# A 32-batch graph network with two residual normalisations: row sums of squares by 32x32 block transposes, and a new order of the steps

## The diff under test

The sum of squares is made in another way. VectorE transposes each 32x32 block of the folded squares and adds within blocks of 32, which leaves 4 partial sums for each half and partition; these 8 numbers are split into high and low parts (ScalarE and VectorE) and TensorE multiplies the 16 columns by a matrix that adds the partitions equal modulo 32. VectorE masks 16 numbers and adds them. The low part of the fold on GpSimd, the 256-column products and the diagonals go. The second normalisation takes its row sum from the residual's instruction and its centred squares from ScalarE, in place of VectorE's statistics and their aggregation. The order within the steps of TensorE, ScalarE and VectorE changes, and with it that of the first and the last batches; three small matrices are built at the start.

```diff
+QUAD = 32
+QUADS = P // QUAD
...
-        fold_h, fold_l = ring("fold_h", [P, N], F32R), ring("fold_l", [P, N], F32R)
-        ssq_diag = ring("ssq_diag", [P, T, P])
+
+        fold_t = ring("fold_t", [P, N])
+        part = ring("part", [P, T, QUADS])
+        part_hl = ring("part_hl", [P, T, 2, QUADS], F32R)
+        picked = ring("picked", [P, T, 2, QUADS])
+        same_row, row_of_32, own_quad = sb("same_row", [P, P], F32R), sb("row_of_32", [P, QUAD]), sb("own_quad", [P, QUADS])
         r2 = ring("r2", [P, T, D])
         x2 = ring("x2", [P, T, D])
 
+        sum2, neg_mean2, sq_sum2 = ring("sum2", [P, T]), ring("neg_mean2", [P, T]), ring("sq_sum2", [P, T])
+        centred_sq = ring("centred_sq", [P, T, D])
...
+        ps_sums = ps_ssq[:, 0, 0:T * 2 * QUADS]
...
             def sum_squares(b):
 
-                if b.bank_reused:
-                    pe.wait_ge(ssq_halves, 2 * b.b)
-
-                pe.wait_ge(fold_l_ready, b.b + 1)
-                nc.tensor.matmul(ps_ssq[:, 0], ones[:, 0:P], fold_h[b.slot][:], start=True, stop=False)
-                nc.tensor.matmul(ps_ssq[:, 0], ones[:, 0:P], fold_l[b.slot][:], start=False, stop=True).then_inc(sum_done, 1)
+                if b.first:
+                    pe.wait_ge(same_row_ready, 1)
+                else:
+                    pe.wait_ge(ssq_ready, b.b)
+                pe.wait_ge(part_l_ready, b.b + 1)
+                nc.tensor.matmul(ps_sums, same_row[:], part_hl[b.slot][:].rearrange("p t h q -> p (t h q)"),
+                                 start=True, stop=True).then_inc(sum_done, 1)
...
             def step(b0, b1, b2, b3):
 
                 y_product(b0)
-                sum_squares(b3)
                 vr_product(b2)
                 x1_transpose(b1)
+                sum_squares(b3)
                 h_product(b0)
...
-            def fold_hi(b):
-                act.wait_ge(fold_ready, b.b + 1)
+            def part_hi(b):
+                act.wait_ge(part_ready, b.b + 1)
                 if b.slot_reused:
                     act.wait_ge(sum_done, b.b - RING + 1)
-                nc.scalar.copy(fold_h[b.slot][:], fold[b.slot][:]).then_inc(fold_h_ready, 1)
+                nc.scalar.copy(part_hl[b.slot][:, :, 0], part[b.slot][:]).then_inc(part_h_ready, 1)
 
             def row_norm(b):
-                act.wait_ge(ssq_halves, 2 * b.b + 2)
+                act.wait_ge(ssq_ready, b.b + 1)
                 nc.scalar.activation(norm[b.slot][:], ssq[b.slot][:], ACT.Sqrt).then_inc(norm_ready, 1)
 
+            def centred_squares_2(b):
+                act.wait_ge(neg_mean2_ready, b.b + 1)
+                for t in range(T):
+                    nc.scalar.activation(centred_sq[b.slot][:, t], r2[b.slot][:, t], ACT.Square,
+                                         bias=neg_mean2[b.slot][:, t:t + 1],
+                                         accum_out=sq_sum2[b.slot][:, t:t + 1]).then_inc(sq_sum2_ready, 1)
+
             def std_2(b):
 
-                act.wait_ge(mv2_ready, 2 * b.b + 2)
+                act.wait_ge(sq_sum2_ready, 2 * b.b + 2)
+                nc.scalar.activation(std2[b.slot][:], sq_sum2[b.slot][:], ACT.Sqrt, bias=eps[:, 0:1],
+                                     scale=1.0 / D).then_inc(std2_ready, 1)
+
+            def std_2_of_variance(b):
+
+                act.wait_ge(mv2_ready, 2 * (b.b - (B - 3)) + 2)
                 nc.scalar.activation(std2[b.slot][:], mv2[b.slot][:, :, 1], ACT.Sqrt,
                                      bias=eps[:, 0:1]).then_inc(std2_ready, 1)
 
             def step(b_next, b0, b1, b2, b3, b4):
                 y_hi(b0)
-                row_norm(b3)
+                part_hi(b3)
                 std_2(b4)
                 if b_next:
                     x_hi(b_next)
                 x1T_hi(b1)
+                row_norm(b3)
+                s_hi(b2)
                 v_hi(b2)
-                s_hi(b2)
                 square(b2)
                 g_hi(b1)
-                fold_hi(b2)
+                centred_squares_2(b3)
                 std_1(b0)
                 layernorm_1(b0)
...
-            def pick_sums(b):
+            def transpose_blocks(b):
+                dve.wait_ge(fold_ready, b.b + 1)
+                nc.vector.transpose(fold_t[b.slot][:], fold[b.slot][:]).then_inc(fold_t_ready, 1)
+
+            def sum_blocks(b):
+                dve.wait_ge(fold_t_ready, b.b + 1)
+                nc.vector.tensor_reduce(part[b.slot][:].rearrange("p t q -> p (t q)"),
+                                        fold_t[b.slot][:].rearrange("p (q m) -> p q m", m=QUAD),
+                                        AXIS.X, ALU.add).then_inc(part_ready, 1)
+
+            def part_lo(b):
+                dve.wait_ge(part_h_ready, b.b + 1)
+                if b.slot_reused:
+                    dve.wait_ge(sum_done, b.b - RING + 1)
+                lo_part(part_hl[b.slot][:, :, 1], part[b.slot][:], part_hl[b.slot][:, :, 0]).then_inc(part_l_ready, 1)
+
+            def pick_quads(b):
 
                 dve.wait_ge(sum_done, b.b + 1)
-                for t in range(T):
-                    nc.vector.tensor_tensor_reduce(out=ssq_diag[b.slot][:, t], in0=ps_ssq[:, 0, t * P:(t + 1) * P],
-                                                   in1=ident[:], scale=1.0, scalar=0.0, op0=ALU.mult, op1=ALU.add,
-                                                   accum_out=ssq[b.slot][:, t:t + 1]).then_inc(ssq_halves, 1)
+                nc.vector.tensor_tensor(picked[b.slot][:].rearrange("p t h q -> p (t h) q"),
+                                        ps_sums.rearrange("p (k q) -> p k q", q=QUADS),
+                                        own_quad[:].unsqueeze(1).to_broadcast([P, T * 2, QUADS]),
+                                        ALU.mult).then_inc(picked_ready, 1)
+
+            def add_quads(b):
+                dve.wait_ge(picked_ready, b.b + 1)
+                nc.vector.tensor_reduce(ssq[b.slot][:], picked[b.slot][:].rearrange("p t h q -> p t (h q)"),
+                                        AXIS.X, ALU.add).then_inc(ssq_ready, 1)
...
-            def residual_2_half(b, t):
+            def residual_2_half(b, t, row_sum=None):
                 nc.vector.scalar_tensor_tensor(r2[b.slot][:, t], o_half(b, t)[:, t], inv_norm[b.slot][:, t:t + 1],
-                                               x1[b.slot][:, t], ALU.mult, ALU.add).then_inc(r2_halves, 1)
+                                               x1[b.slot][:, t], ALU.mult, ALU.add, row_sum).then_inc(r2_halves, 1)
...
+            def mean_2(b):
+                dve.wait_ge(r2_halves, 2 * b.b + 2)
+                nc.vector.tensor_scalar(neg_mean2[b.slot][:], sum2[b.slot][:], -1.0 / D, None,
+                                        ALU.mult).then_inc(neg_mean2_ready, 1)
...
             def shift_2(b):
+                dve.wait_ge(rstd2_ready, b.b + 1)
+                nc.vector.tensor_tensor(shift2[b.slot][:], neg_mean2[b.slot][:], rstd2[b.slot][:],
+                                        ALU.mult).then_inc(shift2_ready, 1)
...
             def step(b0, b1, b2, b3, b4):
-                statistics_2(b4)
-                dve.wait_ge(st2_halves, 2 * b4.b + 2)
-                pick_sums(b3)
-                variance_2(b4)
+                transpose_blocks(b3)
+                sum_blocks(b3)
                 y_lo(b0)
+                part_lo(b3)
+                scale_2(b4)
+                shift_2(b4)
+                weigh(b2)
+                pick_quads(b3)
+                add_quads(b3)
+                x1T_lo(b1)
                 invert_norm(b3)
                 residual_2(b3)
-                scale_2(b4)
-                weigh(b2)
-                x1T_lo(b1)
                 v_lo(b2)
+                mean_2(b3)
                 residual_1(b0)
                 statistics_1(b0)
                 dve.wait_ge(st1_halves, 2 * b0.b + 2)
-                shift_2(b4)
+                g_lo(b1)
                 variance_1(b0)
-                g_lo(b1)
                 scale_and_shift_1(b0)
...
+            dve.wait_ge(ident_ready, 1)
+            nc.vector.tensor_reduce(row_of_32[:], ident[:].rearrange("p (q m) -> p m q", m=QUAD),
+                                    AXIS.X, ALU.add).then_inc(row_of_32_ready, 1)
+            nc.vector.tensor_reduce(own_quad[:], ident[:].rearrange("p (q m) -> p q m", m=QUAD),
+                                    AXIS.X, ALU.add).then_inc(own_quad_ready, 1)
+            dve.wait_ge(row_of_32_ready, 1)
+            nc.vector.tensor_copy(same_row[:].rearrange("p (q m) -> p q m", m=QUAD),
+                                  row_of_32[:].unsqueeze(1).to_broadcast([P, QUADS, QUAD])).then_inc(same_row_ready, 1)
+            dve.wait_ge(own_quad_ready, 1)
...
-            def fold_lo(b):
-                pool.wait_ge(fold_h_ready, b.b + 1)
-                if b.slot_reused:
-                    pool.wait_ge(sum_done, b.b - RING + 1)
-                nc.gpsimd.tensor_tensor(fold_l[b.slot][:], fold[b.slot][:], fold_h[b.slot][:].bitcast(F32),
```

(146 more changed lines are left out.)

## What the kernel has to compute

```python
y   = adj @ x[b];  h = y @ W + bias
x1  = layernorm(x[b] + h)                     # over features
q, k, v = x1 @ Wq.T, x1 @ Wk.T, x1 @ Wv.T
rel = adj.T * (q @ k.T)                       # 256 x 256
rel = rel / norm(rel, axis=rows' columns)     # one norm per row
out[b] = layernorm(x1 + rel @ v)
```

## Baseline

| | before |
|---|---|
| median of 3 runs | 311.97 us (311.27 to 313.16) |
| profiled execution, its own time | 312.35 us |
| its span | 310.2 us |
| TensorE matmul / weight load busy | 301.8 us (97%) / 283.5 us (91%) |
| VectorE busy | 255.9 us (82%) |
| GpSimd busy | 198.7 us (64%) |
| ScalarE busy | 190.4 us (61%) |
| chain that ended last | TensorE 89%, VectorE 5%, ScalarE 3% |
| granted TensorE clock | 0.997 of full |

### One profiled run, no edit

How to read it: one execution, slowest core, us unless ns; L and a number is a source line. 1 busy time by engine, 2 the same in 40 slices (tenths; PEclk the granted TensorE clock), 3 DMA queues, 4 the chain that set the end, 5 groups by cost and what they waited for, 6 DMA issues and landing times.

```text
span 310.2 us, 7343 instructions
## 1 busy us (share of the span) xinstructions
PE 301.8 (97%) x2172; PEld 283.5 (91%) x2172; DVE 255.9 (82%) x869; ACT 190.4 (61%) x422; POOL 198.7 (64%) x225
## 2 busy tenths in 40 slices
PE   7999999999999999999999999999999999999993
PEld 6899899999999999999999999999999999999892
DVE  2986688888888888888888888888888888888896
ACT  3466556665765665665666576566567566656561
POOL 2535566768666767776676867676776667686543
PEclk9999999999999999999999999999999999999998
DMA  6520002211022211012222011212101211200013
GB/s 194 162 69 3 0 1 70 68 69 41 31 68 70 70 68 52 26 57 68 68 68 67 35 33 68 68 68 68 45 34 57 68 68 68 68 34 2 35 61 110
DMA packets 10639, 18.41 MB, mean 59 GB/s; under 512 B 1152, under 2 KB 2304, under 8 KB 10624
## 3 DMA queue, kind: packets, MB, share of 16 engines
q1 hardware_dynamic: 10336, 17.96, 17.7%
q10 hardware_dynamic: 288, 0.26, 0.2%
HBM read 9.83 MB, written 8.39 MB: 59 GB/s over the span
## 4 chain that ended last, share of the span: by engine, by line
PE 89%; DVE 5%; ACT 3%; issue 2%; POOL 1%; DVEq 0%; POOLq 0%
PE ps_o L271 13%; PE ps_vr L326 9%; PE ps_vr L324 9%; PE ps_vr L330 9%; PE ps_h L249 5%; PE ps_h L257 5%; PE ps_h L253 5%; PE ps_g L253 5%; PE ps_g L257 5%; PE ps_g L249 5%; PE ps_y L253 4%; PE ps_x1T L279 4%; PE ps_y L249 4%; PE ps_y L257 4%; PE ps_ssq L349 1%
## 5 line engine op out<-in xcount | busy, mean ns | idle before, releaser
L974 POOL TENSOR_TENSOR s_l<-s,s_h 128x512 fp32r<-128x512 f32 x31 | 40.3, 1299 | 64.2 <-ACT s_h L546 64.2
L950 POOL TENSOR_TENSOR x_l<-x_in,x_h 128x512 fp32r<-128x512 f32 x30 | 38.7, 1290 | 19.0 <-ACT x_h L493 15.8
L513 ACT ACTIVATE x<-r,shift,rstd 128x256 f32<-128x256 f32 x63 | 34.5, 595 | 20.3 <-DVE shift L705 19.5
L522 ACT CAST x1T_h<-ps_x1T 128x512 fp32r<-128x512 f32 x32 | 18.8, 587 | 45.2 <-PE ps_x1T L279 45.2
L956 POOL TENSOR_TENSOR xb<-x_in,bias_in 128x512 f32<-128x512 f32 x32 | 41.7, 1305 | 4.4 <-DMA bias_in<-in_L_gnn_bias_dram 2.5
L324 PE MATMUL ps_vr<-vg_h,x1T_h 128*128 128x512 f32 x120 | 37.2, 391 | 0.0
L326 PE MATMUL ps_vr<-vg_h,x1T_l 128*128 128x512 f32 x120 | 37.2, 391 | 0.0
L330 PE MATMUL ps_vr<-vg_l,x1T_h 128*128 128x512 f32 x120 | 37.1, 390 | 0.0
L967 POOL TENSOR_SCALAR x<-r,rstd,shift 128x256 f32<-128x256 f32 x62 | 34.1, 561 | 1.8 <-DVE shift L780 1.7
L988 POOL TENSOR_TENSOR fold_l<-fold,fold_h 128x256 fp32r<-128x256 f32 x30 | 22.2, 739 | 16.3 <-ACT fold_h L556 16.3
L674 DVE TENSOR_TENSOR x1T_l<-ps_x1T,x1T_h 128x512 fp32r<-128x512 f32 x32 | 22.1, 692 | 11.4 <-ACT x1T_h L522 11.4
(11 more groups left out here) (184 smaller groups left out, 879.2 us busy)
## 6 DMA issues: line engine op xcount, KB each, us to landing
x_in<-in_x_dram SPq DMA_DIRECT2D x32, 256.0 KB, 2.7
out_dram<-x SPq DMA_DIRECT2D x31, 256.0 KB, 2.0
w_in<-in_L_gnn_weight_dram SPq DMA_DIRECT2D x1, 256.0 KB, 3.6
wq_in<-in_L_gnn_Wq_dram SPq DMA_DIRECT2D x1, 256.0 KB, 3.9
wk_in<-in_L_gnn_Wk_dram SPq DMA_DIRECT2D x1, 256.0 KB, 4.0
wv_in<-in_L_gnn_Wv_dram SPq DMA_DIRECT2D x1, 256.0 KB, 4.9
adj_in<-in_adj_dram ACTq DMA_DIRECT2D x1, 128.0 KB, 2.4
adj_in<-in_adj_dram SPq DMA_DIRECT2D x1, 128.0 KB, 2.9
```

Source lines behind the costliest of these rows:

```text
L513: last = nc.scalar.activation(x1[b.slot][:, t], r[b.slot][:, t], ACT.Identity, bias=shift1[b.slot][:, t:t + 1], scale=rstd1[b.slot][:, t:t ...
L950: nc.gpsimd.tensor_tensor(x_l[b.slot][:], x_in[b.slot][:], x_h[b.slot][:].bitcast(F32), ALU.subtract).then_inc(x_l_ready, 1)
L974: nc.gpsimd.tensor_tensor(s_l[b.slot][:], s[b.slot][:], s_h[b.slot][:].bitcast(F32), ALU.subtract).then_inc(s_l_ready, 1)
```

## Expected

The prediction took TensorE to bound the kernel wherever the change acts. It took 4.2 us off 312.0 and added 0.3 for new waits, giving 308.1 us, range 305.5 to 313.5.

## On the chip

The kernel now needs 9.5% more time.

The changed kernel takes 341.69 us (median of four runs, 341.32 to 342.21) against 311.75 us for the kernel before on the same chip: 1.095 times as long, with a 95% interval of 1.092 to 1.099. The prediction was 308.1 us, in a range of 305.5 to 313.5.

The account below looks back on a forecast made before the run.

Parts of the forecast that it names:

- TensorE bounds the kernel: Steady step of 9.16 us: TensorE always busy, so only what leaves it shortens the step, unless another engine's order limits.
- Two products go and one of 16 columns stays: TensorE's sum of squares: 0.23 us replaced by 0.06 to 0.12, gaining 0.11 to 0.17 us a step, 3.3 to 5.1 overall.
- the 4.2 us of the sum: Whole kernel: the gain subtracted from 312.0 us for TensorE's shorter work over the 30 products of the trace.
- The rest: Work on VectorE and ScalarE: off the path if the order holds, VectorE near 7.9 us of about 9.0, ScalarE about 7.
- The sum of busy time: VectorE's step: 7.91 us, losing 1.4, gaining two instructions of 0.42 each and 0.7 of tiny operations, put near 7.9.
- new waits: Whole kernel: small new waits were allowed 0.3 us, added to the forecast time.
- Five tiny operations on VectorE: VectorE's step: some five added tiny operations, estimated at 0.7 us together.
- the strongest way to slower: Loop of VectorE and ScalarE: at 9.3 us instead of 9.0, 28 steps cost 4 us more, 316 us; slower overall 0.17.
- ScalarE's squares ahead of the first normalisation: ScalarE's order: squares standing before the first normalisation, given as part of why the two-engine loop might reach 9.3 us.
- The small matrices at the start: Kernel start: building them should fit in the wait for the first load.

## Afterwards

### Why the prediction was wrong

The main cause first. The change left TensorE less to do, and made another loop the limit: VectorE's instructions in their fixed order, ScalarE's square root in the middle, then ScalarE's first normalisation and the high part of y, and back to VectorE. That loop takes 10.11 us a step in the changed kernel, where the step before was 9.16 us. Two things make it so long, and both were shown by runs. With two tiny VectorE instructions (the second normalisation's negative mean and shift, two columns each) rewritten in one-column form, so that they no longer wait for the GpSimd instruction beside them, the kernel went from 341.7 to 322.4 us and the step to 9.51 us. With VectorE's order at the end of the step also as before, it went to 311.4 us and the step to 9.08 us. So 0.60 us of the step of 10.11 went with the stalls and 0.43 with the order. Both sizes are borne out by other figures. In three steps in the middle of the changed kernel the negative mean took 0.62, 0.55 and 0.56 us and the shift 0.16, 1.28 and 0.16, together 0.79 us a step more than the 0.16 us that each takes when nothing holds it; the one-column pairs hold VectorE about 0.2 us a step longer than free two-column ones, which leaves 0.6 us by this estimate. And with the two-column forms kept and the shift moved to where GpSimd is idle, the swap of the low part of g and the aggregation alone took the step from 9.54 to 9.14 us, and the kernel from 323.4 to 313.4. Times 28 steps the 0.95 us above the kernel before are 26.6 of its 29.9 us; the rest lies in steps near the start and the end, and was not taken apart.

The two causes came on top of a loop that had little room left, and what had filled the room was not tested by a run. In the kernel before, VectorE waited 11.4 us in all for the high part of the transposed x1 and 5.9 us for the joint v/rel product, slack in which a longer loop costs nothing; in the kernel with both causes removed the same two waits are 2.5 and 0.3 us. The change puts small instructions into VectorE's order between the low part of y and the scale and shift of the first normalisation, where these waits lie; the statistics and diagonals that it takes away stood outside that stretch.

Point by point:

- The prediction held that TensorE bounds the kernel, so that only what leaves it shortens the step, unless another engine's order becomes the limit. That is right of the kernel before, and the condition at its end is what happened. In the chain of the changed kernel TensorE fell from 89% to 1%.
- Two products go and one of 16 columns stays; that was to give 0.11 to 0.17 us less a step, 3.3 to 5.1 us in all. The mechanism is right and the size too large. With both causes of delay removed the small product takes 0.11 to 0.13 us of TensorE's time where the two took 0.23, the low end of the term. But the step is only 0.08 us shorter than before, and of the whole time 0.8 us is left as a gain (0.997, 0.996 to 0.999); the 4.2 us of the sum did not arrive even then.
- The rest was to be off the path, since VectorE would stay near 7.9 us of busy time in a step of 9.0 and ScalarE near 7. This is the step that failed. The sum of busy time was about right, though its terms (7.91 less 1.4, plus twice 0.42 and 0.7) give 8.05 and not 7.9: in the kernel with one-column forms VectorE is busy 82.1% of a 9.51 us step, 7.8 us. But a sum of busy time does not bound a loop that goes through two engines. In that kernel VectorE waited 0.6 to 0.9 us a step for the high part of y, 0.36 for ScalarE's square root and 0.20 in most steps for its own inverse of the norm, and those waits belong to the loop. All that the sum had for new waits was 0.3 us in the whole kernel. In the kernel before, the 0.66 us low part of g ran beside the root; in the change it stands ahead of the aggregation that the root waits for. With only this place changed back, the shift being out of GpSimd's way in both kernels, the time went from 323.4 to 313.4 us.
- Five tiny operations on VectorE were put at 0.7 us. This is the mis-sized term. Three of them took 0.16 or 0.17 us each; but the negative mean took 0.57 us on the mean and the shift 0.62, with 1.28 us in 10 of its 29 instructions. Each slow one ended together with a GpSimd instruction that had begun first. Moved to where GpSimd was idle, the same two-column shift took 0.16 us every time.
- As the strongest way to slower the prediction named the loop of VectorE and ScalarE: if it came to 9.3 us the time would be 316. This was the right loop, at a chance of 0.17, but its size was guessed, with no walk along the rows in the new order. One of its reasons did not hold: ScalarE's squares ahead of the first normalisation cost nothing, as ScalarE stood idle for about 1.1 us between them and the root. The place of the low part of g was not named. Without the stalls the loop measured 9.5 us, and the stalls, which no term held, brought it to 10.1.
- The small matrices at the start were to fit in the wait for the first load, and they did: the first multiplication by the weights (s) starts at 24.49 us in both kernels.

On those stalls the Trainium skill, on the page "SBUF — State Buffer" under "Who interferes with whom", says that VectorE and GpSimd share a pair of ports as an exclusive lock, that a VectorE instruction with two SBUF inputs contends with a GpSimd one that reads SBUF, and that "Issue order, not op shape, decides who blocks". By that rule the two-column shift, with both inputs in SBUF, must wait for the whole GpSimd instruction if that began first, whatever its own size. The trace of the changed kernel agrees: about 1.28 us in all 10 instructions where GpSimd had begun 0.02 to 0.03 us earlier, 0.16 us or less in all others, where it began 0.05 us later or more, or did not run. The same section lets a tensor-scalar instruction take both ports in a two-port mode; the two-column negative mean, at 0.55 us until the end of GpSimd's fold of the squares, agrees. That it was this mode which held it is inferred from the page, not shown by a run.

One reading of the profile, TensorE's busy time, on which the prediction leant too, was right of the kernel before and would mislead here. In the stretch from 100 to 200 us the kernel with one-column forms reads as in the first line below, and the one that has VectorE's old order as well as in the second (the columns: stretch, its length, busy us of TensorE, weight load, VectorE, ScalarE and GpSimd with the number of instructions, granted clock, DMA share, GB/s):

```profile
100.00:200.00 100.00, 99.94 (x683) 90.95 (x682) 82.09 (x292) 68.78 (x181) 58.01 (x63) 1.00 0.17 56
```

```profile
100.00:200.00 100.00, 100.00 (x719) 93.97 (x718) 85.31 (x310) 72.11 (x187) 62.41 (x67) 1.00 0.17 58
```

TensorE is "busy" 99.9% and 100% of the time, yet the first shows 683 matmuls and the second 719. In the first the matmuls start late at three places of a step, where they need what VectorE has just written (by 0.25, 0.07 and 0.09 us in the step from 161.86 us), and the modelled end of the one before covers the gap. The distance between starts, or the count, tells it; the busy share does not. The Trainium skill, on the page "Perfetto Trace Analysis" under "Identifying the Most-Contended Engine", says that the busy share of matmuls is no good measure of how near a kernel is to the limit and points to the weight loads' share; that one did tell the two apart here, 90.95% against 93.97%.

### What to carry to other kernels

When work moves between engines, add up the loop as well as the loads: walk from one instruction through its consumers on the other engines back to itself in the next step, in each engine's new order, and compare that with the step. In such a loop keep something to do beside every wait for another engine; here one swap, of a 0.66 us instruction and the aggregation that a root waits for, was worth 10 us. Tiny VectorE instructions are not free where GpSimd works beside them: one with two columns and both inputs in SBUF took about 1.28 us in place of 0.16, and a one-column form, or a place where GpSimd is idle, avoided that.

### What the runs showed of the hardware that was not expected

- A VectorE instruction on 128x2 numbers took 0.16 us alone and about 1.28 us beside a GpSimd instruction that had begun first. Pairs of 128x1 tensor-scalar instructions at the same place, beside the same GpSimd instruction, took 0.34 us.
- Between about 100 and 285 us the slow shift came in every third step (steps of 9.66, 9.83 and 10.85 us in turn), decided by less than 0.1 us in which of the two engines started first. What sets the rhythm of three is open: the kernel with one-column forms, which has no such stall, has a weak one too (9.47, 9.49 and 9.57 us).
- A 16-column product with its own weight load took 0.11 to 0.13 us of TensorE's time, as much as one of 256 columns (0.11 to 0.12 us between starts). By these figures, narrowing a single product from 256 to 16 columns would have given nothing there; the gain is that of dropping the second of the two.
